# A many-stage network kernel: one block for loads and weight preparation, and the long convolutions written out with seven Toeplitz groups held

**Profiler page.** One profiled execution on the slowest core, in us unless ns is written; L12 is line 12 of the kernel. 1 busy time (PEld: TensorE's weight loads), 2 busy tenths in 40 slices (PEclk: granted clock), 3 DMA queues, 4 the chain that ended last, 5 costly groups with the idle time before them and its releaser, 6 DMA issues. The chain is left out here.

```text
span 2243.5 us, 41956 instructions
## 1 busy us (share of the span) xinstructions
PE 1739.6 (78%) x15249; PEld 1183.5 (53%) x15249; DVE 1484.2 (66%) x3138; ACT 1065.9 (48%) x1895; POOL 148.6 (7%) x232
## 2 busy tenths in 40 slices
PE   1399999566666888856666599777978999999888
PEld 1144444355444566635555466335755776677566
DVE  3455454699995788868999633346753777777756
ACT  0288888454553333145555200124862555555377
POOL 0000000000001233300000011340000000000000
PEclk9999999788886899978888699998986999999989
DMA  4000000000000000001100000791000000000001
GB/s 179 7 2 2 2 2 2 1 0 0 0 0 0 1 1 1 1 1 33 33 28 29 29 0 0 233 311 55 0 1 1 2 2 2 2 2 2 2 28 47
DMA packets 59896, 58.46 MB, mean 26 GB/s; under 512 B 1904, under 2 KB 59504, under 8 KB 59504
## 3 DMA queue, kind: packets, MB, share of 16 engines
q1 hardware_dynamic: 59760, 56.56, 8.0%
HBM read 47.77 MB, written 8.78 MB: 25 GB/s over the span
## 5 line engine op out<-in xcount | busy, mean ns | idle before, releaser
L422 ACT ACTIVATE spike_w<-banks 128x1024 f32<-128x1024 f32 x256 | 244.6, 1025 | 44.3 <-PE banks L457 43.2
L775 PE MATMUL banks<-weights,fp_xq 128*128 128x128 f32 x128 | 35.7, 434 | 189.8 <-DVE fp_xq L550 189.8
L1739 DVE TENSOR_REDUCE gqa_nmx<-banks 128x2 f32<-128x256 f32 x128 | 54.4, 425 | 149.5 <-PE banks L1928 149.5
L1819 ACT ACTIVATE gqa_pr<-banks 128x768 f32<-128x768 f32 x128 | 103.9, 811 | 93.4 <-PE banks L1939 88.6
L471 PE MATMUL banks<-spike_w,spike_vp 128*32 128x256 f32 x2048 | 137.9, 387 | 3.1 <-ACT spike_w L422 1.4
L783 PE MATMUL banks<-wguT,fp_xqT 128*128 128x352 f32 x256 | 126.2, 582 | 7.1 <-DVEq L661 3.8
L1277 PE MATMUL banks<-taps_w,hyena_xnT 128*128 128x384 f32 x384 | 131.2, 493 | 0.0
L1537 DVE SCALAR_TENSOR_TENSOR ternary_hl<-banks,ternary_hr 128x512 fp32r<-128x512 f32 x128 | 86.2, 691 | 64.1 <-ACT ternary_hr L1576 64.1
L775 PEld LDWEIGHTS banks<-weights,fp_xq 128*128 128x128 f32 x128 | 22.9, 217 | 196.7 <-DVE fp_xq L550 196.7
L1753 DVE RECIPROCAL gqa_total<-gqa_total 128x128 f32<-128x128 f32 x128 | 120.0, 941 | 7.7 <-ACT gqa_total L1825 7.7
L151 DVE BATCH_NORM_STATS2 st<-x 128x6 f32<-128x128 f32 (+1 forms) x512 | 111.3, 280 | 12.8 <-DMA x<-scratch 3.5
(11 more groups left out here) (257 smaller groups left out, 4364.7 us busy)
## 6 DMA issues: line engine op xcount, KB each, us to landing
hyena_toep<-filters SPq DMA_DIRECT2D x64, 512.0 KB, 5.4
raw_weights<-in_wr SPq DMA_DIRECT2D x1, 4596.0 KB, 13.9
x<-in_x SPq DMA_DIRECT2D x4, 1024.0 KB, 15.7
scratch<-x SPq DMA_DIRECT2D x16, 256.0 KB, 2.1
x<-scratch SPq DMA_DIRECT2D x16, 256.0 KB, 2.8
out<-x SPq DMA_DIRECT2D x16, 256.0 KB, 2.3
weights<-in_wf SPq DMA_DIRECT2D x1, 1096.5 KB, 16.1
filters<-filter_h SPq DMA_DIRECT2D x1, 384.0 KB, 2.5
```

The source lines that it names most:

```text
L422: act.activation(w[:, u % RING, 2 * half:2 * half + 2, :, :].rearrange("p g m n -> p (g m n)"), banks_of(u, half).rearrange("p a n -> p (a ...
L1819: act.activation(pr[:, n % 2, u], Y2, ACT.Exp).then_inc(expd, 1)
```

**Timings so far.**

| what | value |
| --- | --- |
| time, median of three runs | 2248.44 us |
| profiled execution, its own time | 2245.23 us |
| its span in the trace | 2243.5 us |
| granted TensorE clock, mean | 0.907 |
| PE busy | 1739.6 us (78%) |
| VectorE busy | 1484.2 us (66%) |
| ScalarE busy | 1065.9 us (48%) |
| GpSimd busy | 148.6 us (7%) |
| DMA queue q1 | 56.56 MB, 8.0% of 16 engines' span |

**Computes.**

```python
x = x + spike_attention(layernorm(x))
x = x + fp4_ffn(layernorm(x))          # weights quantised to blockwise FP4
x = x + window_attention(layernorm(x))
x = x + fp4_ffn(layernorm(x))
x = x + hyena(layernorm(x))            # below
x = x + ternary_ffn(layernorm(x))      # weights quantised to -1, 0, 1
x = x + gqa(layernorm(x))
x = x + ternary_ffn(layernorm(x))

# hyena: L = 256, D = 128, order 2
h = sin(10 * (pe @ w1.T + b1)) @ w2.T + b2          # one filter of L taps per order and channel
h = (h * decay + filt_bias) / L
p = depthwise_conv3(u @ w_in.T + b_in, conv_w, conv_b)   # 3 * D channels: x1, x2, v
for o in range(2):
    v = x_o * causal_long_conv(v, h[o])             # along the L positions, per channel
y = v @ w_out.T + b_out
```

**Patch.** The loads, all preparations and the first statistics become one block. The raw weights arrive in three parts, between the parts of x; VectorE's preparations are put in one order with the statistics of the x chunks between them, and some copies and the products of taps and biases are GpSimd's. In the hyena stage the Toeplitz ring has seven tiles instead of four, the first seven transfers are issued in the projection's block, the loops of the convolution block are written out with one semaphore per kind of step, and ScalarE's two copies of a group are one. The removed functions stand above in full; of the diff, the body of the preparations, whose arithmetic is as before, and most removed lines are left out.

```diff
-def load(core, x_dram, raw_dram):
...
+def load_and_prepare(core, x_dram, raw_dram, filters):
...
+            def raw_part(i):
+                at, end = core.raw_parts[i]
+                sp.dma_start(core.raw[:, at:end], raw_dram[:, at:end]).then_inc(raw_in[i], 16)
+            def x_part(c):
+                b = c * CHUNK
+                sp.dma_start(core.x[:, b:b + CHUNK, :, :], x_dram[:, b:b + CHUNK]).then_inc(x_in[c], 16)
+            raw_part(0)
             sp.dma_start(core.w[:, :], core.wf_dram).then_inc(w_in, 16)
...
+            x_part(0)
+            raw_part(1)
+            x_part(1)
+            raw_part(2)
+            for c in range(2, n_chunks):
+                x_part(c)
+            sp.wait_ge(filtered, 1)
+            sp.dma_start(filters.rearrange("o c t -> c o t"), h[:, :, :]).then_inc(stored, 16)
+            sp.wait_ge(w_in, 16)
+            sp.wait_ge(stored, 16)
+        @block.gpsimd
+        def _(pool):
+            pool.wait_ge(w_in, 16)
+            pool.tensor_copy(core.ones128[:, :], core.col("ones"))
+            pool.tensor_copy(core.identb[:, :], core.col("ident"))
+            pool.tensor_copy(core.ones_row[:, :], core.col("ones")[:, 0:1].broadcast_to([P, F_HID]))
+            pool.tensor_copy(core.windows_of[:, :], core.col("windows_of"))
+            pool.wait_ge(raw_in[2], 16)
+            taps = core.col("taps").rearrange("p (t n) -> p t n", t=3)
+            pool.tensor_copy(core.causal[:, :], core.col("causal"))
+            for t in range(3):
+                last = pool.tensor_tensor(core.taps_w[:, t, :], core.col("w_inT"), taps[:, t, :], ALU.mult)
+            last.then_inc(rows_at, 1)
+            b_in, cb = core.col("h_b_in")[0:1, :], core.col("conv_b")[0:1, :]
+            pool.wait_ge(rows_at, 1)
+            for t in range(3):
+                last = pool.tensor_tensor(row[:, t, :], b_in, taps[0:1, t, :], ALU.mult)
+            last.then_inc(rows_at, 1)
+            pool.wait_ge(rows_at, 2)
+            pool.tensor_tensor(row[:, 3, :], row[:, 1, :], cb, ALU.add).then_inc(rows_at, 1)
+            pool.tensor_scalar(row[:, 4, :], row[:, 0, :], -1.0, None, ALU.mult)
+            pool.tensor_scalar(row[:, 5, :], row[:, 2, :], -1.0, None, ALU.mult).then_inc(rows_ok, 1)
...
+            def chunk_stats(c):
+                dve.wait_ge(x_in[c], 16)
+                for k in range(c * CHUNK // 2, (c + 1) * CHUNK // 2):
+                    core.take_stats(dve, k)
...
+            q_chain.body(0)
+            dve.wait_ge(raw_in[0], 16)
+            dve.tensor_copy(bias_high[:, :], core.col("biases")).then_inc(split, 1)
+            def while_scaled(i):
+                split_biases()
+                dve.wait_ge(q_scaled, 1)
+            quantise(dve, q_chain, [(q_src, qa[:, :, :], qu[:, :, :], q_max[:, :], q_inv[:, :], qq[:, :, :])],
+                     q_ready, while_scaled)[0].then_inc(quantised, 1)
+            chunk_stats(0)
+            turned_fp4()
+            b1_rounded = ternary_totals()
+            filter_phase()
+            ternary_weights(b1_rounded)
+            chunk_stats(1)
+            filter_taps()
+            gqa_weights()
+            chunk_stats(2)
+            hyena_bias()
+            for c in range(3, n_chunks):
+                chunk_stats(c)
+        @block.scalar
+        def _(act):
+            act.wait_ge(q_ready, 1)
+            act.activation(qu[:, :, :], q_src, ACT.Copy, scale=SHRINK)
+            act.activation(qa[:, :, :], q_src, ACT.Abs).then_inc(q_scaled, 1)
+            act.wait_ge(reduced, 1)
+            act.activation(s[:, :], a[:, :], ACT.Sin).then_inc(sine, 1)
+            act.wait_ge(raw_in[1], 16)
+            act.activation(rate[:, :], core.col("filt_decay"), ACT.Exp).then_inc(rated, 1)
+            act.wait_ge(rated, 1)
...
+            pe.wait_ge(w_in, 16)
+            ident, ones = core.col("ident"), core.col("ones")
+            flat = qq[:, :, :].rearrange("p b i -> p (b i)")
+            pe.wait_ge(quantised, 1)
...
+            pe.wait_ge(raw_in[1], 16)
+            pe.matmul(z, core.col("w1T")[0:H_EMB, :], core.col("peT")[0:H_EMB, :],
+                      start=True, stop=True).then_inc(z_ps, 1)
+            pe.wait_ge(totalled, 1)
...
+            pe.wait_ge(rows_ok, 1)
+            pe.wait_ge(rows_at, 3)
+            one, e_first, e_last = (core.col(n)[0:1, 0:P] for n in ("ones", "first", "last"))
+            for half in range(2):
+                out = bank(6 + half)[:, 0:3 * C]
+                pe.matmul(out, one, row[:, 3, :], start=True, stop=False)
+                pe.matmul(out, one, row[:, 0, :], start=False, stop=False)
+                pe.matmul(out, one, row[:, 2, :], start=False, stop=False)
+                edge, r = (e_last, 4) if half == 0 else (e_first, 5)
+                last = pe.matmul(out, edge, row[:, r, :], start=False, stop=True)
+            last.then_inc(bias_ps, 1)
...
-    GR, RING = C // 4, 4
+    GR, RING, HELD = C // 4, 4, 7
+    groups = range(H_ORDER * GR)
...
+        toep = sb("toep", [P, HELD, 4, L])
         zeroed = sem("zeroed")
         normed, xT_ps, xT_sb, p_ps, p_sb = (pair(n) for n in ("normed", "xT_ps", "xT_sb", "p_ps", "p_sb"))
 
-        toep_in, v_in, conv_ps, conv_sb, turned, gated = (
-            pair(n) + pair(n + "2") for n in ("toep_in", "v_in", "conv_ps", "conv_sb", "turned", "gated"))
+        toep_in = [sem(f"toep_in{r}") for r in range(HELD)]
+        v_in, conv_ps, conv_sb, turned, gated = (sem(n) for n in ("v_in", "conv_ps", "conv_sb", "turned", "gated"))
+        def load_toeplitz(sp, n):
+            base = filters[n // GR, 0, PAD - P + 1:PAD]
+            at, r = base.offset + 4 * (n % GR) * (PAD + L), n % HELD
+            sp.dma_start(toep[:, r], bass.AP(filters.tensor, at, [[1, P], [PAD + L, 4], [1, L]])).then_inc(toep_in[r], 16)
         with ExitStack() as ctx2:
             block = ctx2.enter_context(nc.Block())
+            @block.sync
+            def _(sp):
+                for n in groups[:HELD]:
+                    load_toeplitz(sp, n)
...
+                for n in groups[HELD:]:
+                    sp.wait_ge(conv_ps, n + 1 - HELD)
+                    load_toeplitz(sp, n)
 
             @block.gpsimd
             def _(pool):
...
+                for n in groups:
+                    reach(pool, conv_ps, n + 1 - RING)
+                    reach(pool, gated, n + 1 - GR)
+                    for half, v in enumerate(channels(n, H_ORDER)):
+                        last = pool.tensor_copy(vg[:, n % RING, half], v)
+                    last.then_inc(v_in, 1)
 
             @block.tensor
             def _(pe):
...
+                def convolve(n):
+                    u = n % RING
+                    pe.wait_ge(toep_in[n % HELD], 16 * (n // HELD + 1))
+                    reach(pe, v_in, n + 1)
+                    reach(pe, conv_sb, n + 1 - RING)
+                    for half in range(2):
+                        for j in range(4):
+                            last = pe.matmul(ps[32 * j:32 * j + 32, u, half * P:L], vg[:, u, half, j, :],
+                                             toep[:, n % HELD, j, 0:L - half * P], start=(half == 0),
+                                             stop=(half == 1), skip_group_check=True)
+                    last.then_inc(conv_ps, 1)
+                def turn(n):
+                    u = n % RING
+                    reach(pe, conv_sb, n + 1)
+                    reach(pe, gated, n + 1 - RING)
+                    for half in range(2):
+                        last = pe.transpose(ps[:, RING + u, half * P:(half + 1) * P],
+                                            conv[:, u, half * P:(half + 1) * P], core.col("ident"))
+                    last.then_inc(turned, 1)
+                for n in groups:
+                    convolve(n)
+                    if n:
+                        turn(n - 1)
+                turn(groups[-1])
 
             @block.scalar
             def _(act):
...
+                for n in groups:
+                    u = n % RING
+                    reach(act, conv_ps, n + 1)
+                    reach(act, turned, n + 1 - RING)
+                    act.activation(conv[:, u, :].rearrange("p (h t) -> p h t", h=2),
+                                   ps[:, u, 0:L].rearrange("p (h t) -> p h t", h=2)[:, :, ::-1],
+                                   ACT.Copy).then_inc(conv_sb, 1)
 
             @block.vector
             def _(dve):
...
+                for n in groups:
+                    reach(dve, turned, n + 1)
+                    reach(dve, v_in, n + 1)
+                    y = ps[:, RING + n % RING, 0:L].rearrange("p (h j b) -> p h j b", h=2, j=4)
+                    for half, (v, x) in enumerate(zip(channels(n, H_ORDER), channels(n, n // GR))):
+                        last = dve.tensor_tensor(v, y[:, half], x, ALU.mult)
+                    last.then_inc(gated, 1)
...
-            load(core, pair_major(dram["x"]), dram["wr"])
-            prepare_biases(core)
```

(190 more changed lines are left out.)

201 lines of the change are left out of this document (16 added, 185 removed).

**Predicted.** VectorE was taken to bound the stretch before the first normalisation, the DMA engines the convolutions. From 2248.4 us, gains of 45 and 11 gave 2192 us, range 2179 to 2205.

**After the run.** Run time went down by 2.8%.

The kernel after the change takes 2182.23 us (median of four runs, 2181.07 to 2183.82) against 2247.07 us before: a ratio of 0.9717, 95% interval 0.9706 to 0.9729, or 64.8 us less. The forecast was 2192 us, 2179 to 2205.

The account below looks back on a forecast made before the run.

Parts of the forecast that it names:

- The first block: Before the first normalisation: VectorE sets the end, 5 + 36 + about 7 = 48 us in place of 93.7; gain 45 us.
- the bias matmuls: Before the first normalisation: expected near 44 us, behind GpSimd's products; a later end would mean less gain.
- GpSimd's share: Before the first normalisation: about 5.5 us of small copies and products move from VectorE to GpSimd.
- the 7 us for waits and slower work: First block: about 7 us for waits that stay: ScalarE in the quantiser, the sine, slower work while GpSimd runs.
- The rate stays: Convolutions: DMA engines are the limit, share 1.01 at 307 GB/s, and the change leaves that rate as it is.
- The head start itself: Convolutions: seven of 64 transfers run under the projections, 7 x 1.65 = 11.6 us off the queue; stretch's gain 11 us.
- PE's first landing: Convolutions: PE starts without the 4 us of first landing.
- wait for the eighth transfer: Convolutions: the eighth transfer waits for the first convolution, some 2.5 us, against the head start's gain.
- The loops and the joined copy give nothing: Convolutions: joined scalar copies and written-out loops lie beside the limit and give nothing.
- The feared wait for code fetched through busy DMA engines: Convolutions: PE's written-out code waits per group, 64 x 3.75 = 240 us, so about 2430 us; slower given 0.02.

**Why the kernel became faster, and where the forecast was off.**

The change takes 64.8 us (2247.07 to 2182.23). Two thirds are the block ahead of the first normalisation, which begins 43.9 us earlier (50.65 us for 94.54): VectorE starts on the first part of the weights, and it has other work while it would wait for other engines. 17.7 us are the hyena stage (262.3 us for 280.0): about half from the seven Toeplitz transfers that run ahead under the projections, half from a higher rate of the rest, which a ring of more than four tiles allows. The written-out loops have no share in it that shows.

**The first block: right in size, wrong in its path.** The forecast said that VectorE alone would set the end: a start near 5 us, 36 us of work, 7 us of waits and lengthened operations, and an end at 48 us for 93.7, 45 us gained. Measured are a start at 5.67, 39.7 us of work, 4.4 us of waits, an end at 49.7 us, and 43.9 us gained. But the end follows another path. VectorE sets it only up to 27.9 us, where the filters' sine can begin; from 28.40 to 45.57 us it is PE, with 17.2 us of matmuls one after the other, the last 10.6 of them for the bias; then VectorE has 4.1 us of copies and statistics left. With all weights ahead of x, PE's series began 11.65 us later and so did the first normalisation, while VectorE's wait for PE doubled to 4.94 us. That the sum came out is in part luck: VectorE's own work happened to fill all but 2.4 us of the time that PE needed. The forecast had the bias matmuls end near 44 us, behind GpSimd's products; they ended at 45.6, behind PE's own matmuls for the filters and the attention weights.

Of the 43.9 us, VectorE's earlier start is 15.2 (5.67 us for 20.83), its shorter waits 26.7 (5.3 us in all for 32.1) and less work 2.0. The largest of the old waits was 10.7 us for the bias matmuls, and it is 2.4 now. The order and the parts of the loads alone are worth 11.65 us, as the run with all weights ahead of x shows; the other 32 us, eight blocks made into one with the statistics between the preparations, were not taken apart by a run.

**GpSimd's share: wrong.** The forecast counted 5.5 us of copies and products as work taken off VectorE. With the largest part of it, 4.4 us, given back to VectorE the kernel took 2180.28 us, the same as 2182.23 within the noise, and the first normalisation began 2.25 us earlier. There are two reasons. Put behind the ternary weights, as in that run, the work comes after the sine, where VectorE has to wait for PE, so taking it off VectorE saves nothing. And GpSimd, at work on it, slowed VectorE ahead of the sine: three operations of 64x256 took 3.40 us instead of 1.32, and the sine began 2.85 us later. The Trainium skill, page GPSIMD Engine Reference, section Specifications, says that GpSimd shares its SBUF interfaces with VectorE and that they contend when VectorE reads two SBUF inputs or runs in a 2-port mode; the trace agrees for that operation, which has two inputs in SBUF (3.40 against 1.32 us). In the forecast's sum the 7 us for waits and slower work covered it: busy time and waits together came to 44.1 us for the 43 of the forecast.

**"The rate stays": wrong.** The forecast took the convolutions to be held by full DMA engines, at a share of 1.01 and 307 GB/s, one transfer per 1.65 us, and gave the change only the seven turns of the head start, 11 us. Measured are 17.7 us. The head start is worth 8.5 us of it: with seven tiles but no head start the stage took 270.8 us for 262.3. The other 9.2 us are the rate, which rises to a steady 348 GB/s, 1.51 us per 524,288 bytes. What held it before was the ring of four. With the loops written out but four tiles, the rate was 309 GB/s, with the old dips to about 200, and the stage took 275.7 us; with five tiles it was 348 GB/s and 264.8 us. PE's clock is not the reason: at four tiles and a granted clock of 1.00 the rate was 313. That sharp step has an arithmetic, an estimate from the rows: a tile needs 3.9 us from issue to landing at the least, 0.9 us for its matmuls, and up to 1.2 us in which PE is at the group before it, so 6.0 us; four tiles at 1.51 us allow 6.03 us, which leaves no slack for any late step, and five allow 7.5. What starts each single dip was not traced.

The Trainium skill, page DMA: Bandwidth & Descriptors, section Specifications, gives about 358 GB/s as the HBM limit per core, half of what a stack of two cores has. The loads at the start of before (361 GB/s over 20 us) and the 348 GB/s after lie within 3% of it; no run here shows whether it is this limit that holds them. The convolutions before lay lower, at 320 GB/s in their middle and 307 over the whole stretch.

**The head start itself: a little over-sized**, 11 us forecast and 8.5 measured with the loads alone moved. The forecast named 11.6 us for seven turns, 4 us for PE's first landing and 2.5 us of wait for the eighth transfer; with the 4 us that is 13.1, without it 9.1, and its 11 is neither. The 4 us do not count where the queue is the limit, since the first transfer of the convolutions' block has to land in both cases. At the full rate seven turns are 10.6 us, and the eighth transfer, which waits for the first convolution, is issued at 1370.73 us, 1.8 us after the block's first work at 1368.95: 8.8 us. The two errors, a smaller head start and an overlooked rate, leave 6.7 us more than forecast in this stage; 1.1 us less in the first block, and 1.9 us of scatter in stages that did not change, make 7.5 of the 8.4 us by which the gain of 64.8 exceeds the forecast's 56.4.

**The loops and the joined copy give nothing: right.** Written out with four tiles and no head start, the kernel was 44.5 us faster than before, with some 4 us of uncertainty, and 43.8 of that came from the first block; its hyena stage took 283.4 us against 280.0. The feared wait for code fetched through busy DMA engines (2430 us) did not appear: the 0.16 MB on the instruction queue in the convolution block passed beside transfers that kept their 348 GB/s.

**What to carry to other kernels.**

A DMA share near 1 over a stretch does not prove that the engines are full: compare the rate with the highest that the same kernel reaches elsewhere, and look at it in slices of about a microsecond, where a ring that is too short shows as dips. Size such a ring by the turn of one buffer (issue to landing, plus its use, plus the wait for its use) over the time of one transfer, and take one buffer more; here that gives five, and five did nearly all that seven did. An engine that is busy for most of a block need not set its end: where it still waits late in the block, follow that wait back, engine by engine, and see which of its work stands on the path. Start that work on the first part of the data. Moving work to GpSimd pays only if it leaves the path, and it can slow the engine that it is taken from.

**What the runs showed of the hardware.**

- With up to four transfers of 512 KB in flight, 305 to 320 GB/s; with up to five or seven, a steady 348. From issue to landing they took 5.8, 6.6 and 8.8 us: beyond five, more in flight only lengthens the queue.
- The same VectorE operation took 2.6 times as long (3.40 us for 1.32) beside GpSimd products on tensors in SBUF. In the run with all weights first, a product of 128x1120 took 2.04 us beside GpSimd and 1.32 alone, while the one-input maximum over 128x1120 took 1.31 us in both. Another operation with one input was slowed too: one on 128x70 took 1.01 us beside GpSimd and 0.20 alone.
- A DMA share of 1.09 in the windows view goes with the steady 348 GB/s; the share is not capped at 1, and 1.01 to 1.04 went with 307 to 320 GB/s.
